# Early products reordered and padded, and the order of the routing steps, in a vision tower on one core

**Profile.** One profiled execution on the slowest core, in us unless ns is written; L12 is line 12 of the kernel. 1 busy time (PEld: TensorE's weight loads), 2 busy tenths in 40 slices (PEclk: granted clock), 3 DMA queues, 4 the chain that ended last, 5 costly groups with the idle time before them and its releaser, 6 DMA issues.

```text
span 420.3 us, 7041 instructions
## 1 busy us (share of the span) xinstructions
PE 377.6 (90%) x2438; PEld 312.4 (74%) x2438; DVE 235.0 (56%) x674; ACT 174.0 (41%) x463; POOL 146.5 (35%) x129
## 2 busy tenths in 40 slices
PE   0697898899999999998897799989999999999985
PEld 0444667677877877786585577979899899899884
DVE  2600564986687587568757379622384484574420
ACT  1152234688478668767624512002222232232221
POOL 7777184002265234000012006700633624534224
PEclk9998558999999999999899889999999999999999
DMA  8961000002356000000000002248427438343012
GB/s 196 367 241 7 1 1 0 2 0 48 106 211 236 0 0 0 0 2 2 2 0 2 0 0 89 100 136 291 129 51 251 159 103 261 127 133 80 6 19 25
DMA packets 14826, 35.55 MB, mean 85 GB/s; under 512 B 3728, under 2 KB 10368, under 8 KB 13520
## 3 DMA queue, kind: packets, MB, share of 16 engines
q1 hardware_dynamic: 8656, 24.73, 17.5%
q0 software_dynamic: 6144, 10.48, 10.1%
HBM read 27.48 MB, written 7.75 MB: 84 GB/s over the span
## 4 chain that ended last, share of the span: by engine, by line
PE 70%; DVE 12%; ACT 6%; issue 4%; DMA 3%; POOL 3%; SPq 2%; ACTq 0%; POOLq 0%; DVEq 0%
PE bank L975 11%; PE bank L520 7%; PE bank L698 5%; PE bank L522 5%; PE bank L521 5%; PE bank L524 5%; PE bank L523 5%; PE bank L682 4%; PE bank L670 4%; PE bank L783 4%; PE bank L571 2%; POOL slots_in L473 2%; DVE wins L1574 2%; DVE negmax L1347 1%; ACT prob L1083 1%
## 5 line engine op out<-in xcount | busy, mean ns | idle before, releaser
L1164 ACT ACTIVATE gate<-bank 128x320 f32<-128x320 f32 (+1 forms) x60 | 28.2, 470 | 84.0 <-PE bank L524 84.0
L1477 DVE TENSOR_TENSOR he<-gate,bank 128x320 f32<-128x320 f32 x48 | 23.4, 487 | 59.9 <-ACT gate L1164 59.9
L975 PE MATMUL bank<-w2e,he 128*128 128x192 f32 (+1 forms) x288 | 50.0, 330 | 2.0 <-issue 1.1
L485 POOL DMA_INDIRECT out_tokens<-ye,wn x24 | 36.6, 1525 | 38.6 <-ACT ye L1196 30.1
L975 PEld LDWEIGHTS bank<-w2e,he 128*128 128x128 f32 (+1 forms) x288 | 43.5, 172 | 6.9 <-issue 4.8
L1083 ACT ACTIVATE prob<-bank,negmax 128x256 f32<-128x256 f32 x96 | 44.5, 472 | 7.9 <-DVE negmax L1347 7.9
L1347 DVE TENSOR_REDUCE negmax<-bank 128x2 f32<-128x512 f32 x48 | 32.9, 685 | 11.6 <-PE bank L670 11.3
L495 POOL TENSOR_SCALAR we<-raw 128x3072 fp32r<-128x3072 f32 x6 | 16.5, 2752 | 53.6 <-PE bank L524 47.1
L383 POOL DMA_INDIRECT g<-in_x,idx_s x32 | 31.2, 976 | 10.3 <-issue 9.4
L682 PE MATMUL bank<-ident,prob 128*128 128x128 f32 x192 | 30.3, 281 | 3.1 <-ACT prob_t L1092 3.0
L1355 DVE TENSOR_SCALAR prob<-prob,rinv 128x256 f32<-128x256 f32 x96 | 30.8, 363 | 1.7
(11 more groups left out here) (230 smaller groups left out, 891.7 us busy)
## 6 DMA issues: line engine op xcount, KB each, us to landing
raw<-in_w SPq DMA_DIRECT2D x8, 1536.0 KB, 6.9
w2e<-in_w SPq DMA_DIRECT2D x6, 576.0 KB, 5.2
slots_in<-empty POOLq DMA_DIRECT2D x4, 645.0 KB, 3.9
xd<-slots_in SPq DMA_DIRECT2D x8, 258.0 KB, 5.0
raw<-in_w POOLq DMA_DIRECT2D x4, 384.0 KB, 3.5
w2e<-in_wqkv SPq DMA_DIRECT2D x1, 1152.0 KB, 6.6
wq_rest<-in_wqkv SPq DMA_DIRECT2D x1, 1152.0 KB, 9.3
w2e<-in_w POOLq DMA_DIRECT2D x2, 576.0 KB, 5.5
```

Source lines behind the costliest of these rows:

```text
L485: nc.gpsimd.indirect_dma_start(out=out, out_offset=bass.IndirectOffsetOnAxis(ap=wn[0:rows, par, s, 1:2].bitcast(I32), axis=0), in_=ye[0:ro ...
L975: t = mm(bank[0:rows, 2 + (3 * par + s) % 2, 0:D], he[:, m, s * P:s * P + rows], w2e[:, par, m], start=(m == 0), stop=(m == FM - 1))
```

**Timings so far.**

| | before |
|---|---|
| median of 3 runs | 421.58 us |
| profiled execution, its own time | 422.26 us |
| its span | 420.3 us |
| TensorE busy | 377.6 us, 90% |
| VectorE, ScalarE, GpSimd busy | 235.0, 174.0, 146.5 us |
| mean granted TensorE clock | 0.954 |
| chain that ended last, by engine | PE 70%, DVE 12%, ACT 6%, issue 4%, DMA 3%, POOL 3% |
| gathers on GpSimd, L383 | 32 of 976 ns |
| scatters on GpSimd, L473 | 16 of 995 ns |

**Reference program.**

```python
def _level(x, idx, W, b, p, gp):          # levels 0, 1, 2: p = 1, 2, 4
    t = x.reshape(Bsz, C, h, p, h, p).transpose(0, 2, 4, 3, 5, 1).reshape(Bsz, h * h, p * p * C)
    t = t[:, idx]                          # order along a Hilbert curve
    t = t.reshape(Bsz, h * h // gp, gp * p * p * C)
    return t @ W.T + b
outs = [outs[0]] + [_interp_linear(o, n_tokens) for o in outs[1:]]
h = jnp.concatenate(outs, axis=-1) @ Wf.T + bf

# attention on layernorm(h); 12 heads of 64
logits = jnp.einsum('bhtd,bhsd->bhts', q, k) / SCALE      # SCALE = 1/8
o = jnp.einsum('bhts,bhsd->bhtd', jax.nn.softmax(logits, axis=-1), v)
h = h + cat(o) @ W_out.T

# experts on flat = layernorm(h)
probs = jax.nn.softmax(flat @ Wr, axis=-1)
topk_p, topk_i = jax.lax.top_k(probs, TOP_K)
topk_p = topk_p / jnp.clip(topk_p.sum(-1, keepdims=True), 1e-09)
score = jnp.where(assigned, w_tok, -jnp.inf)
order = jnp.argsort(-score, axis=1)[:, :capacity]          # 320 best tokens of each expert
dispatch = flat[order]
gate = jax.nn.silu(jnp.einsum('ech,ehi->eci', dispatch, w1))
up = jnp.einsum('ech,ehi->eci', dispatch, w3)
expert_out = jnp.einsum('eci,eih->ech', gate * up, w2) * weight_sel[..., None]
routed = jnp.zeros((n, h)).at[order.reshape(-1)].add(expert_out.reshape(-1, h))
h = h + routed + jax.nn.silu(flat @ s1) * (flat @ s3) @ s2
```

**Patch.** In the prologue the products that pick level 1 are issued in four groups between the steps of level 2, each product after its own one-hot piece; the copies of the picked rows move ahead on ScalarE, and the copy of the attention weights goes behind level 1. `keep_busy(n)` issues n products of 512 columns into bank 7 that nothing reads; they stand in six places, 14 of them behind a wait for the first 11 gathers of the second half and 12 before the first image. The split of the second side of the query weights is cut in two, with the first query and key between. The first scores are issued ahead of the first key projections that follow, and the split of the shared expert's weights on GpSimd goes from one block ahead of the first image to pieces between its heads. In the routing stretch, five hidden steps in place of four are issued ahead of the choice, the first score rows go ahead of the transposes of the second choice, a copy of the token rows goes behind a silu on ScalarE, and slots are found and rows scattered tile by tile, where there were six groups.

```diff
@@ -189,7 +189,8 @@
...
         idx12_in, x12_in = sem("idx12_in"), sem("x12_in")
-        g0_in = [sem("g0_in_half0"), sem("g0_in_half1")]
+        EARLY = 11
+        g0_in = [sem("g0_in_half0"), sem("g0_in_half1_early"), sem("g0_in_half1_last")]
@@ -291,12 +292,9 @@
...
         HI_PIECES, LO_PIECES = 4, 3
-        NPRE, NGAP = 4, 5
+        NGAP = 5
         X2_BANK = (6, 7, 6, 1)
         MSTEPS = [(c, m) for c in range(N // SHARED_CHUNK) for m in range(FM)]
-        GROUPS = ((0, 1), (2, 3), (4,), (5,), (6,), (7,))
         COUNT_BANK = (None, 7, 7, 7, 7, 0, 2, 0)
@@ -381,7 +379,7 @@
...
                     nc.gpsimd.indirect_dma_start(out=g0[:, half, g, :], out_offset=None, in_=ins["x0"],
-                                                 in_offset=bass.IndirectOffsetOnAxis(ap=idx0[:, c:c + 1], axis=0)).then_inc(g0_in[half], 16)
+                                                 in_offset=bass.IndirectOffsetOnAxis(ap=idx0[:, c:c + 1], axis=0)).then_inc(g0_in[half + (c >= GP + EARLY)], 16)
@@ -423,14 +421,8 @@
...
-            pool.wait_ge(xn_ready, 1)
             pool.wait_ge(first_raw_in[0], 16)
-            for q in range(HI_PIECES):
-                hi_piece(0, ws[:], q)
-            for q in range(LO_PIECES):
-                lo_piece(0, ws[:], q)
-            for q in range(LO_PIECES):
-                tail_piece(0, ws[:], q)
+            split_between(0, ws[:], 1, None)
             pool.wait_ge(raw_split, 1)
@@ -466,13 +458,12 @@
...
             pool.wait_ge(xs1_ready, 1)
-            for i, tiles in enumerate(GROUPS):
-                pool.wait_ge(slot_ready, i + 1)
-                for t in tiles:
-                    for k in range(2):
-                        nc.gpsimd.indirect_dma_start(out=slots_in, out_offset=bass.IndirectOffsetOnAxis(ap=slot[:, k, t:t + 1], axis=0),
-                                                     in_=xs[:, k, t, :], in_offset=None, bounds_check=SLOTS - 1,
-                                                     oob_is_err=False).then_inc(scattered, 16)
+            for t in range(NT):
+                pool.wait_ge(slot_ready, t + 1)
+                for k in range(2):
+                    nc.gpsimd.indirect_dma_start(out=slots_in, out_offset=bass.IndirectOffsetOnAxis(ap=slot[:, k, t:t + 1], axis=0),
+                                                 in_=xs[:, k, t, :], in_offset=None, bounds_check=SLOTS - 1,
+                                                 oob_is_err=False).then_inc(scattered, 16)
@@ -544,6 +535,23 @@
...
             t.then_inc(picked, 1)
+            def pick_1(pieces):
+                for k in pieces:
+                    pe.wait_ge(picks, k + 2)
+                    for half in range(2):
+                        for i, part in enumerate((x12_lo, x12_hi)):
+                            t = mm(bank[0:B * C1, 4 + half, :], part[:, k * B * C1:(k + 1) * B * C1],
+                                   onehot[:, k * N1 + half * 512:k * N1 + (half + 1) * 512], start=(i == 0 and k == 0), stop=(i == 1 and k == 7))
+                        if k == 7:
+                            t.then_inc(picked, 1)
+            def keep_busy(n):
+                for _ in range(n):
+                    mm(bank[:, 7, :], x12_hi[:, 0:P], x12_hi[:, 0:512], start=True, stop=True)
+            pick_1(range(3))
             pe.wait_ge(consts_in, 16 * 12)
@@ -551,42 +559,42 @@
...
             t.then_inc(turned, 1)
+            pick_1(range(3, 5))
             pe.wait_ge(grouped, 1)
...
             t.then_inc(pe_tok, 1)
+            pick_1(range(5, 7))
...
             t.then_inc(pe_tok, 1)
+            pick_1(range(7, 8))
...
                 mm(bank[0:EMB, 6 + half, :], o2s[:], i2m[:, half], start=True, stop=True).then_inc(pe_tok, 1)
-            pe.wait_ge(picks, 2)
-            for half in range(2):
-                for i, part in enumerate((x12_lo, x12_hi)):
-                    for k in range(8):
-                        t = mm(bank[0:B * C1, 4 + half, :], part[:, k * B * C1:(k + 1) * B * C1],
-                               onehot[:, k * N1 + half * 512:k * N1 + (half + 1) * 512], start=(i == 0 and k == 0), stop=(i == 1 and k == 7))
-                t.then_inc(picked, 1)
             for half in range(2):
...
             t.then_inc(turned, 1)
+            pe.wait_ge(tok_copied, STEP["i2_1"])
+            keep_busy(2)
             pe.wait_ge(grouped, 2)
...
+            keep_busy(2)
             pe.wait_ge(tok_copied, STEP["t1"])
...
             t.then_inc(pe_tok, 1)
+            keep_busy(1)
             pe.wait_ge(tok_copied, STEP["o1"])
@@ -616,14 +624,19 @@
...
             fuse(0, (0, 1))
+            pe.wait_ge(g0_in[1], 16 * EARLY)
+            keep_busy(14)
             pe.wait_ge(grouped_0, 2)
             turn_half(1, 0, 1)
+            keep_busy(1)
             level_0(1, 0, 1, "t0_1a")
+            keep_busy(1)
             pe.wait_ge(tok_copied, STEP["a_1a"])
...
             level_0(1, 1, B, "t0_1b")
+            keep_busy(12)
@@ -715,15 +728,15 @@
...
             project_q(0, 1)
+            scores(0, 0, first=True)
             pe.wait_ge(h_in, 3)
...
             project_k(0, 1)
-            scores(0, 0, first=True)
             project_q(0, 2)
...
             pe.wait_ge(wo_in, 16)
+            scores(0, 1)
             project_k(0, 2)
-            scores(0, 1)
             turn_probs(0, 0)
@@ -862,7 +875,7 @@
...
             shared_part(1, 1)
-            for n in range(2, NPRE):
+            for n in range(2, NGAP):
                 shared_hidden(n)
@@ -871,9 +884,20 @@
...
                 x.then_inc(sct_done, 1)
-            for n in range(NPRE, NGAP):
-                shared_hidden(n)
+            def score_rows(i):
+                t, k = divmod(i, 2)
+                for half in range(t // (NT // 2), 2):
+                    first = max(t * P, half * 512)
+                    x = mm(bank[:, 2 - 2 * k + half, first - half * 512:512], oh_t[:, k, t * P:(t + 1) * P], sc_t[:, first:(half + 1) * 512],
+                           start=True, stop=True)
+                x.then_inc(rank_rows, 1)
+            shared_part(NGAP, 0)
+            pe.wait_ge(late_zeroed, 4)
+            pe.wait_ge(sct_copied, 2)
             pe.wait_ge(sc_lo_ready, 1)
+            score_rows(0)
             for t in range(NT):
...
@@ -902,41 +925,33 @@
...
                 elif t == 3:
-                    pe.wait_ge(count_read, 3)
+                    pe.wait_ge(count_read, 4)
                 else:
...
-            n = NGAP
             for i in range(2 * NT):
                 t, k = divmod(i, 2)
-                b0 = 2 - 2 * k
-                if i < 2:
-                    pe.wait_ge(sct_copied, 2 + i)
-                else:
+                if i == 1:
+                    pe.wait_ge(sct_copied, 3)
+                if i > 1:
                     pe.wait_ge(rank_read, i - 1)
-                for half in range(t // (NT // 2), 2):
-                    first = max(t * P, half * 512)
-                    x = mm(bank[:, b0 + half, first - half * 512:512], oh_t[:, k, t * P:(t + 1) * P], sc_t[:, first:(half + 1) * 512],
-                           start=True, stop=True)
-                x.then_inc(rank_rows, 1)
+                if i:
+                    score_rows(i)
                 if k == 0 and t > 4:
                     if t == 7:
-                        pe.wait_ge(count_read, 4)
+                        pe.wait_ge(count_read, 5)
                     count_wins(t, range(2 * t - 1))
...
-                    if t == 2:
-                        pe.wait_ge(count_read, 1)
-                    if t == 4:
-                        pe.wait_ge(count_read, 2)
+                    if 2 <= t <= 4:
+                        pe.wait_ge(count_read, t - 1)
                     count_wins(t, range(2 * t - 1 if t > 4 else 0, 2 * t)).then_inc(wins_counted, 1)
-                if n < len(MSTEPS):
-                    shared_part(n, k)
-                    n += k
-                else:
-                    shared_tile(k)
-            assert n == len(MSTEPS)
+                part = i + 1
+                if NGAP + part // 2 < len(MSTEPS):
+                    shared_part(NGAP + part // 2, part % 2)
+                elif k == 1:
+                    shared_tile(t - (NT - 2))
             for t in range(2, NT - 2):
@@ -1007,6 +1022,10 @@
...
+            def copy_picked(half):
+                sc.wait_ge(picked, 2 + half)
+                fn(x1p[:, half * 512:(half + 1) * 512], bank[0:B * C1, 4 + half, :], ACT.Copy).then_inc(picked_copied, 1)
             sc.wait_ge(picked, 1)
@@ -1017,18 +1036,17 @@
...
             for half in range(2):
+                copy_picked(half)
+            for half in range(2):
                 copied(f"i2_{half}", lambda: fn(cat_b[0:EMB, half].rearrange("p b t -> p (b t)"), bank[0:EMB, 6 + half, :],
                                                 ACT.Identity, bias=bcat[0:EMB, 1:2]))
-            sc.wait_ge(wqkv_in, 16 * KC)
-            for c in range(KC):
```

(64 more changed lines are left out.)

**Predicted.** It took TensorE's half clock and gather wait to bound the prologue, GpSimd's 16 scatters the routing stretch, with VectorE limiting next; 6 us plus about 5 us gave 410.5 us, range 405.5 to 416 us.

**After the run.** New time over old: 0.9731, so faster.

| | before | changed |
|---|---|---|
| median device time | 421.82 us (4 runs, 420.88 to 422.74) | 410.11 us (4 runs, 409.64 to 412.71) |
| profiled execution, its span | 422.26 us, 420.3 us | 412.71 us, 410.6 us |
| mean granted TensorE clock in the profile | 0.954 | 0.973 |

The ratio is 0.9731, 95% interval 0.969 to 0.9772: 11.7 us faster by the medians. The profiled execution of the changed kernel is the slowest of its four; the others were granted 0.982 to 0.985 and span 407.5 to 408.3 us. So its trace shows some 2.5 us less than the change usually brings.

What follows compares the result with a forecast made beforehand.

Steps and rivals of the forecast that it cites:

- Both terms: Whole kernel: 6 us from the prologue and about 5 us from the routing stretch.
- The clock in the prologue: Prologue, 45 to 65 us: unread products fill the wait for the second half; held clock returns up to 4 us, 3 counted.
- The split query piece: Prologue, VectorE: the 1.89 us second query piece moves from ahead of the first query rest behind the first key, returning all.
- The earlier start behind level 1: Prologue, TensorE: level-1 products slide into level 2's waits, some 3 us; gathers issue until about 43 us, about 1 us kept.
- the 1 us counted for GpSimd's split: First image: GpSimd's split of the shared weights moves into it and may cost it 1 us.
- the 1 us counted for issuing the first scores sooner: Prologue: the first scores go ahead of a projection and four fusions, about 1 us.
- the prologue's 6 us: Prologue: 6 us in all, from the clock, level-1 move, query piece and first scores, with GpSimd's split a possible cost.
- two terms of 1 us: Prologue: about 1 us kept from sliding level-1 products, about 1 us from issuing the first scores sooner.
- The routing stretch: Choice to scatters: copy moved, first score rows earlier, hidden step during choice, tiles sent singly; GpSimd about 8 us sooner, about 5 remain.
- The forecast that VectorE would become the limit: Routing stretch: VectorE must find eight groups of slots in place of six and becomes the limit, so about 5 us remain.
- The feared end: Prologue and first image: clock stays 0.50, unread products delay second half and first turn, 425 us; slower by over 0.5%: 0.05.

**Why the prediction was right.**

The forecast was 410.5 us, from about 6 us in the prologue and 5 us in the routing stretch, and the change measured 410.11 us (ratio 0.9731, 0.969 to 0.9772). The main cause is shown by the halves: with the prologue's part alone the kernel took 414.79 us beside 421.51 us, 6.7 us less, and with the routing stretch's part alone 414.74 us, 6.8 us less. In the second half it is the order of the steps on TensorE and VectorE: with the other two parts of that half taken back, the kernel kept its time (410.29 us). Both terms were of the right size, the second somewhat small; that the halves add to 13.5 us and the whole is 11.7 us lies within the intervals.

**The clock in the prologue: right in kind; how much of it arises in the prologue isn't shown.** The step was that unread products in TensorE's wait for the gathered pixels keep the clock up, for 3 of at most 4 us. Without the 33 products the changed kernel took 414.29 us in place of 410.11, 4.2 us more, and its executions were granted 0.953 to 0.960 of full speed over their span, those of the change 0.973 to 0.987. The mechanism as the traces show it: without the products TensorE was granted 0.50 of full speed, the 1.2 GHz level, from 38 to 60 us, with nothing to do from 40 to 45 us; before the change it was 0.50 from 44 to 64 us. With them, in the trace of a kernel that has the whole prologue of the change and differs only in the routing stretch (the copy of the token rows and the six groups as before; its profiled execution, 409.83 us, is called the usual one below), it was granted 1.00 from 44 to 70 us. They don't keep the clock, they bring it back: the 14 products began at 38.8 us at the lower level and took 5.38 us, and the clock was 0.78 from 42 to 44 us and 1.00 from there, just ahead of the second half's pixels at 44.9 us. In that kernel's trace, the products and then windows of 2 us (span, then busy time of TensorE, its weight loads, VectorE, ScalarE, GpSimd; granted clock; DMA share; GB/s):

```profile
38.76 5.38 PE L554 MATMUL bank<-x_hi 128*128 128x512 f32 x14 [0.96 <-DMA g<-in_x,idx_s]
...
40.00:42.00 2.00, 2.00 (x6) 1.52 (x6) 0.00 (x0) 0.00 (x0) 1.70 (x2) 0.50 0.15 6
42.00:44.00 2.00, 2.00 (x8) 1.37 (x6) 0.00 (x0) 0.00 (x0) 1.12 (x2) 0.78 0.03 3
44.00:46.00 2.00, 0.75 (x4) 0.30 (x4) 1.06 (x2) 0.27 (x1) 0.00 (x0) 1.00 0.03 3
```

The Trainium skill, "TensorE: Matmul & The Clock Gate", section "Part 1: The HAM clock gate", says that "the default state is throttled, and activity releases the throttle". By it, the filling releases the clock and an unfilled wait doesn't; the trace agrees, 0.50 up to 42 us and 1.00 from 44 us with these products, 0.50 until 60 us without. Work alone did not release it in each stretch: without the products TensorE was busy 4.84 and 4.78 us of the 5 us from 50 and from 55 us, and was granted 0.50 in both. Nor is the clock safe once it is back: of four traces with the change's whole prologue two were granted 1.00 from 44 to 68 us, and two fell to 0.50 again from 48 to 50 us, the profiled execution of the change among them.

Where the 4.2 us arise isn't shown. Without the products the first exponential began at 63.7 us, in the four traces with the change's whole prologue at 60.9 to 63.1 us: 0.6 to 2.7 us, less than the 3 us counted. The choice of experts began at 220.2 us without them and at 218.0 to 220.8 us with them, so at that place the difference lies within what executions differ by. Behind the choice the profiled execution without the products lost 3.5 us on the usual one: 1.7 us up to the first expert's slots, where the last scatter took 4.51 us to land in place of 2.46 us, and 1.8 us after that, nearly all of it in a second fall of the clock at 272 us, where 24 products took 5.79 us in place of 4.11. No unread product stands there, and that these losses belong to the missing products isn't shown.

**The split query piece: right.** A piece of 1.89 us on VectorE ahead of the first rest of a query was to leave that place. The first rest began 1.42 us after the rest of the input was there, in place of 3.20 us (58.27 after 56.85 us, before 60.04 after 56.84 us), 1.8 us sooner. At its new place the piece takes 1.35 us from 60.52 us and still stands in the chain, but it holds up little there: the first scores on TensorE end at about 62.3 us, and the first head's maximum follows at 62.32 us. No run took this step back by itself.

**The earlier start behind level 1: not shown to be the 1 us counted.** The second half's pixels were regrouped at 44.9 us before and at 45.2 us after, since GpSimd's 32 gathers set that time in both. TensorE's first transpose of it came 0.3 us sooner (45.82 to 45.51 us), and the first product behind it 0.6 us sooner (46.76 to 46.16 us). But with the old prologue in another execution (the kernel with the routing stretch's part alone, granted 1.00 from 36 to 44 us) that product began at 45.71 us, sooner than after the change. So against one execution the move of the 9.31 us of level-1 products brought 0.6 us at this place, and against the other nothing.

**The last filling and the first image: a cost that the sum lacked, and one that was too small.** The twelve products ahead of the first image stand in the chain: in the profiled execution of the change the normalized input was ready at 53.2 us and the turn began at 55.05 us, 1.8 us behind it; in the usual execution it is 0.3 us (52.8 and 53.1 us). And the lead of the prologue melts in the first image, from 7.2 us at the first head's exponential to 3.9 us at the sixteenth head's with the prologue's part alone, where 1 us had been counted for GpSimd's split. 1.6 us of this is gone by the third head. The same 1.6 or 1.7 us is gone there in the four traces with the whole order of the change, and nothing in the one with the old prologue, so I take it that the 1 us counted for issuing the first scores sooner moved them and gained nothing behind them. What takes the rest stays open. That GpSimd's split between the heads takes it isn't shown: with the split back in one block the lead still falls from 3.1 us at the third head to 1.0 us at the sixteenth. That kernel took 414.36 us, in two groups of 409.2 to 410.5 and 414.1 to 414.7 us, and its profiled execution, one of the second group, lost 2.6 us to a fall of the clock just ahead of the router's last products. I don't know why it has that fall so often.

So the prologue's 6 us came out as 6.7 us with some luck: two terms of 1 us aren't shown to have brought anything that lasted, and the filling's cost and the lead lost in the first image were counted too low, while the products that nobody reads were worth more in the whole kernel than the 3 us put down for them.

**The routing stretch: right in size, wrong in the parts.** The step named three things: the 1.90 us copy out of ScalarE's way, the first score rows ahead of the other transposes with one hidden step moved into the choice, and slots sent by tile. Only the second counts; its own parts weren't told apart. With the copy back in its place the kernel took 410.62 us; with the copy back and six groups in place of eight 410.29 us, the change's own 410.11 us within the intervals, and the stretch from the choice to the first expert's slots stayed at 48.4 us, 48.5 us in the change and 56.2 us before. The forecast that VectorE would become the limit by finding eight groups in place of six came true for the scatters, and it ate what the tiles brought: by tile the first slots are found 17.6 us after the begin of the choice and GpSimd starts, with six groups only after 21.0 us, but VectorE's last pass then begins 39.1 us after it against 37.8 us, and the last scatter 42.7 us after it either way (263.5 from 220.8 us, 260.7 from 218.0 us). And an earlier scatter would have been worth little: in the change's trace the last work ahead of the first expert's slots, at 269.5 us, is 9.86 us of TensorE's own tiles of the shared expert, and with the six groups TensorE waits 1.0 us for the rows.

Why the order counts is seen in the two traces. Before, TensorE stood for 2.06 us for the end of the choice, ran the 16 transposes mostly at the lower level in 3.0 us, and stood for 3.01 us more for the sixth silu; its granted clock was 0.67 and 0.69 in the 5 us from 230 and from 240 us:

```profile
230.00:235.00 5.00, 3.96 (x19) 3.17 (x20) 3.13 (x9) 1.94 (x2) 0.00 (x0) 0.67 0.00 0
240.00:245.00 5.00, 3.73 (x10) 2.99 (x11) 1.64 (x2) 1.13 (x2) 0.00 (x0) 0.69 0.00 0
```

In the changed order it computes the fifth hidden step in the first wait, the transposes take 1.67 us (229.32 to 230.99 us), its waits in the stretch are of 0.5 us and less, and the clock is 1.00 from 205 us to the end of the stretch. The share of the clock in the 7.7 us and that of the waits themselves weren't told apart by a run.

The feared end, 425 us with the clock at 0.50 and the unread products in the way, did not come in any run. The 14 products did run mostly at the lower level, but ended at 44.1 and 44.6 us in the two traces looked at, ahead of the pixels; the nearest is the 1.8 us above.

**What to carry to other kernels.**

Where a wait of TensorE can't be shortened, count the clock on the far side of it: here 5 us without work lay in 22 us at half speed, and the kernel with products that nobody reads was 4.2 us faster, where the move of 9.3 us of real ones let the next stage start at most 0.6 us sooner. Fill such a wait with the next stage's real work where there is some (the fifth hidden step did this in the routing stretch), and end the filling before the data arrive: twelve products of 2.99 us held up the next step by 0.3 us in one execution and 1.8 us in another. When several steps of a stretch are changed together, take each back by itself before giving it a share: of three in the routing stretch two were worth nothing. And compare such a part by many timed runs rather than by two traces: the same code reached the choice of experts 2.8 us apart in two of them.

**What the runs showed of the hardware.**

The same code met the lower clock at different places in different executions, and its time moved with it. Ten of the last eleven runs of the kernel before lay between 417.93 and 423.24 us. The one with the split in one block fell into two groups 3.6 us apart with nothing between; its two executions near 410 us were granted 0.977 and 0.987 over their span, the four near 414 us 0.967 to 0.971.

I had not expected the lower level to last so long in working stretches: without the unread products TensorE was busy 4.84 and 4.78 us of two stretches of 5 us, and both were granted 0.50.

The last scatter's landing took 2.46 us in one execution and 4.51 us in another of the same 16 scatters, on the path of the first expert.
